# Inverse norms of VectorE placed at other points of its edge sorting, cold lists through DRAM in pairs, another order of the opening

**Profile.** How to read it: one execution, slowest core, us unless ns; L and a number is a source line. 1 busy time by engine, 2 the same in 40 slices (tenths; PEclk the granted TensorE clock), 3 DMA queues, 4 the chain that set the end, 5 groups by cost and what they waited for, 6 DMA issues and landing times.

```text
span 416.4 us, 6622 instructions
## 1 busy us (share of the span) xinstructions
PE 374.6 (90%) x2018; PEld 256.1 (61%) x2018; DVE 327.3 (79%) x1385; ACT 214.7 (52%) x418; POOL 215.6 (52%) x251
## 2 busy tenths in 40 slices
PE   4879999979994999797899999999995989996996
PEld 2735466537562565344598589567963746663996
DVE  0799999999915999977923998995935688849887
ACT  3565777853763676454201451344125275763980
POOL 3203162726322141201577777777877777789820
PEclk9898999995998899789989999999996899997899
DMA  6920000000091000002111100110112001200014
GB/s 249 395 82 2 1 2 1 2 2 1 9 133 20 2 1 0 2 0 28 11 8 10 9 9 9 8 9 9 9 8 11 9 7 8 9 7 0 0 39 166
DMA packets 14473, 13.36 MB, mean 32 GB/s; under 512 B 8667, under 2 KB 12515, under 8 KB 14054
## 3 DMA queue, kind: packets, MB, share of 16 engines
q1 hardware_dynamic: 10342, 11.64, 10.1%
q0 software_dynamic: 4096, 1.32, 5.1%
HBM read 10.42 MB, written 2.52 MB: 31 GB/s over the span
## 4 chain that ended last, share of the span: by engine, by line
DVE 35%; POOL 31%; PE 14%; issue 11%; DMA 5%; ACT 2%; SPq 1%; POOLq 0%; DVEq 0%; ACTq 0%
POOL G L581 31%; DVE work L1095 6%; DVE work L1091 6%; PE bank L813 6%; DVE work L1037 5%; DVE work L1033 5%; DMA work<-cold_d 3%; DVE half_k L1033 2%; DVE work L1151 2%; PE bank L743 2%; DVE work L1252 1%; DVE work L1284 1%; PE bank L631 1%; PE bank L699 1%; PE bank L639 1%
## 5 line engine op out<-in xcount | busy, mean ns | idle before, releaser
L581 POOL DMA_INDIRECT G<-feat_d,slot_s x128 | 132.6, 1036 | 46.7 <-issue 38.7
L928 ACT ACTIVATE hid<-bank,b_sb 128x512 f32<-128x512 f32 x64 | 43.0, 691 | 93.6 <-PE bank L687 93.6
L687 PE MATMUL bank<-xc,w_sb 128*128 128x512 f32 (+1 forms) x128 | 64.0, 628 | 7.8 <-ACT hid L928 7.8
L743 PE MATMUL bank<-work 128*128 128x512 f32 x128 | 69.5, 627 | 1.6 <-ACT work L897 0.7
L699 PEld LDWEIGHTS bank<-w_sb,hid 128*128 128x128 f32 x512 | 63.1, 199 | 10.9 <-issue 10.0
L699 PE MATMUL bank<-w_sb,hid 128*128 128x128 f32 x512 | 64.6, 284 | 0.0
L892 ACT ACTIVATE work<-bank 128x512 f32<-128x512 f32 x64 | 38.4, 602 | 24.1 <-PE bank L735 23.3
L709 PE MATMUL bank<-work 128*128 128x128 bf16 x396 | 47.4, 298 | 3.0 <-DVE work L1258 3.0
L709 PEld LDWEIGHTS bank<-work 128*128 128x128 bf16 x396 | 46.0, 117 | 3.9 <-DVE work L1258 3.2
L1252 DVE TENSOR_SCALAR work<-lo_b 128x264 bf16<-128x264 bf16 x192 | 30.6, 245 | 15.5 <-PE bank L709 14.8
L687 PEld LDWEIGHTS bank<-xc,w_sb 128*128 128x128 f32 x128 | 22.5, 199 | 31.1 <-ACT hid L928 18.3
(11 more groups left out here) (216 smaller groups left out, 597.2 us busy)
## 6 DMA issues: line engine op xcount, KB each, us to landing
work<-in_L_ffn_edge_index SPq DMA_DIRECT2D x2, 2048.0 KB, 12.2
x_sb<-in_x SPq DMA_DIRECT2D x4, 512.0 KB, 15.6
G<-feat_d,slot_s POOLq DMA_INDIRECT x128, 2.8
out<-x_sb SPq DMA_DIRECT2D x8, 256.0 KB, 2.2
work<-cold_d SPq DMA_DIRECT2D x8, 192.0 KB, 8.5
w_sb<-in_L_ffn_W SPq DMA_DIRECT2D x1, 512.0 KB
w_sb<-in_L_ffn_W SPq DMA_DIRECT2D x2, 256.0 KB
feat_d<-F SPq DMA_DIRECT2D x1, 280.0 KB, 6.3
```

Of the source, the lines that this page charges most:

```text
L581: pool.indirect_dma_start(out=G[:, g * S + i, :], out_offset=None, in_=feat_d[:, :], in_offset=bass.IndirectOffsetOnAxis(ap=slot_s[:, g, i ...
L687: mm(bank[f][:, :], w1_sb[:, e, f * P:(f + 1) * P], xc[:, bass.ds(j * CH, CH)], start=True, stop=True).then_inc(s_hid, 1)
L743: mm(bank[B_OUT + k2 % 2][:, :], tT[:, b * MT + m2, :], sim2[:, (i - LAG) % 4, :], start=(m2 == 0), stop=(m2 == MT - 1)).then_inc(s_out, 1)
L928: A(hid[:, e % 2, f, :], bank[f][:, :], ACT.Gelu, bias=b1_sb[:, e, f:f + 1]).then_inc(s_gelu, 1)
```

**Old kernel.**

| | before |
|---|---|
| time, median of 3 | 417.46 us |
| profiled execution | 418.4 us, span 416.4 us |
| TensorE busy | 374.6 us, 90% |
| VectorE busy | 327.3 us, 79% |
| ScalarE busy | 214.7 us, 52% |
| GpSimd busy | 215.6 us, 52% |
| mean granted TensorE clock | 0.939 of full |

**Computes.**

```python
x = x + conv_ref(ln_c(x), W, b)      # x: 4 x 128 x 32 x 32; ln_c: over the 128 channels
t = to_tokens(x)                     # 4 images x 1024 tokens of 128
t = t + ffn_ref(ln_t(t), ...)        # ln_t: over the 128 channels
x = from_tokens(t, x)

def conv_ref(x, W, b):               # per image, n and m over its 1024 places
    xn = xf / max(sqrt(sum_c xf*xf), EPS)
    sim = relu(einsum('bcn,bcm->bnm', xn, xn)) ** 2
    return einsum('bnm,bcm->bcn', sim, W @ x + b)

def ffn_ref(x, ...):                 # 524288 edges, 4 heads, 4 experts, top 2
    h = x @ W_gat                    # 16 features a token
    e = leaky_relu(a_src[src] + a_dst[dst])      # edges and self loops
    alpha = segment_softmax(e, dst)
    agg = segment_sum(h[src] * alpha, dst) + b_gat
    scores = mean over heads of layernorm(agg)   # 4 per token
    w = softmax(top_2(scores))
    return sum over experts of w * (gelu(x @ W1[e] + b1[e]) @ W2[e] + b2[e])
```

**Change tried.** Four things. The inverses stand at other points of VectorE's stream. The cold lists are written to DRAM and read back two blocks at a time, with a signal for each pair, instead of all eight after the last. In the opening the first units and low parts come before the pass over the source indices, the sum of the first squares before the transpose of W, and ScalarE squares before it copies for chunks 0 and 1 (the copy has a semaphore of its own now). The second image is loaded ahead of the target indices `dst`.

```diff
-        reads = ["wT", ("std1", 0), ("std1", 1)]
+        reads = [("std1", 0), "wT", ("std1", 1)]
         for k in range(J + 1):
             reads += [("std1", k + 2)] * (k + 2 < J) + [("std2", k - 1)] * (k >= 1) + ["b1"] * (k == 1)
         SMALLS = len(reads)
...
             load(w_sb[:, :], conv_w, s_w)
             load(cb_row[:, :], row(conv_b).to_broadcast([P, C]), s_cb)
             load(src_i, edges[0].rearrange("(p n) -> p n", p=P), s_src)
+            load(x_sb[:, HW:2 * HW], x_v[1], s_x[1])
             load(dst_i, edges[1].rearrange("(p n) -> p n", p=P), s_dst)
-            for b in range(1, BATCH):
+            for b in range(2, BATCH):
                 load(x_sb[:, b * HW:(b + 1) * HW], x_v[b], s_x[b])
             load(wg_sb[:, :], w_gat, s_wts)
             for d, a in ((asrc, att_src), (adst, att_dst)):
...
             load(b1_row[:, :], b1.rearrange("e (f p) -> (e f) p", p=P), s_wts)
             load(b2_row, b2.rearrange("(a e) c -> a (e c)", a=1).to_broadcast([3, EXPERTS * C]), s_wts)
 
-            sp.wait_ge(s_cold, 1)
-            sp.dma_start(cold_d.rearrange("k p s -> p k s"), cold).then_inc(s_coldw, 16)
-            sp.wait_ge(s_coldw, 16)
-            for k in range(BLOCKS):
-                sp.dma_start(listed[k * BP:(k + 1) * BP, :], cold_d[k:k + 1].rearrange("a p s -> a (p s)").to_broadcast([BP, BW])).then_inc(s_all, 16)
+            for i in range(BLOCKS // 2):
+                sp.wait_ge(s_cold, i + 1)
+                sp.dma_start(cold_d[2 * i:2 * i + 2].rearrange("k p s -> p k s"), cold[:, 2 * i:2 * i + 2, :]).then_inc(s_coldw, 16)
+                sp.wait_ge(s_coldw, 16 * (i + 1))
+                for k in (2 * i, 2 * i + 1):
+                    sp.dma_start(listed[k * BP:(k + 1) * BP, :], cold_d[k:k + 1].rearrange("a p s -> a (p s)").to_broadcast([BP, BW])).then_inc(s_all, 16)
 
             feat_v = feat_d.rearrange("(t p) f -> p t f", p=P)
             for i, (lo, hi) in enumerate(((0, T - QT), (T - QT, T))):
...
 
                 b_spread, b_t = ln1_banks(j)
                 pe.wait_ge(s_rec1, j + 1)
+                pe.wait_ge(s_xc1, j + 1)
                 spread(rnorm1, j, b_spread, ident_u, s_bc1)
                 if j >= 2:
                     pe.wait_ge(s_tTs, j)
...
             pe.wait_ge(s_const, CONSTS)
             center1(0)
             center1(1)
+            var_of(0, 0, s_sq1, s_var1)
             pe.wait_ge(s_w, 16)
             small_bank()
             nc.tensor.transpose(wT_ps, w_sb[:, :], ident[:, :]).then_inc(s_wT, 1)
-            var_of(0, 0, s_sq1, s_var1)
             var_of(0, 1, s_sq1, s_var1)
             spread1(0)
             spread1(1)
...
 
             def keep1(j):
 
+                if j >= 2:
+                    act.wait_ge(s_cen1, j + 1)
+                    act.wait_ge(s_var1, j - 1)
+                A(xc[:, j * CH:(j + 1) * CH], bank[ln1_banks(j)[0]][:, :], ACT.Copy).then_inc(s_xc1, 1)
+                if j >= 2:
+                    square1(j)
+
+            def square1(j):
+
                 act.wait_ge(s_cen1, j + 1)
-                b = ln1_banks(j)[0]
-                A(xc[:, j * CH:(j + 1) * CH], bank[b][:, :], ACT.Copy)
-                if j >= 2:
-                    act.wait_ge(s_var1, j - 1)
-                A(sq[:, j % 2, :], bank[b][:, :], ACT.Square).then_inc(s_sq1, 1)
+                A(sq[:, j % 2, :], bank[ln1_banks(j)[0]][:, :], ACT.Square).then_inc(s_sq1, 1)
 
             def keep2(j):
                 act.wait_ge(s_cen2, j + 1)
...
                 act.wait_ge(s_xn, j + 1)
                 A(xh[:, j * CH:(j + 1) * CH], xs[:, j % 2, :], ACT.Copy).then_inc(s_xh, 1)
 
+            square1(0)
             keep1(0)
+            square1(1)
+            std1_of(0)
             keep1(1)
             act.wait_ge(s_wT, 1)
             A(wT[:, :], wT_ps, ACT.Copy).then_inc(s_small, 1)
-            std1_of(0)
             std1_of(1)
             for j in range(2):
                 high_part(j)
...
                 dve.wait_ge(s_bc1, j + 1)
                 V.tensor_tensor(xs[:, j % 2, :], xc[:, n], bank[ln1_banks(j)[0]][:, :], ALU.mult).then_inc(s_xn, 1)
 
+            def source_keys(n):
+
+                chain(V.tensor_scalar(key[:, n], src_i[:, n], float(LAST), -1.0, ALU.min, ALU.mult))
+
             def low_part(j):
                 n = slice(j * CH, (j + 1) * CH)
                 dve.wait_ge(s_xh, j + 1)
...
             dve.wait_ge(s_const, CONSTS)
             inverse1(0)
             inverse1(1)
+            unit(0)
+            low_part(0)
+            unit(1)
+            low_part(1)
             dve.wait_ge(s_src, 16)
-            step(V.tensor_scalar(key, src_i, float(LAST), -1.0, ALU.min, ALU.mult))
-            unit(0)
-            unit(1)
-            low_part(0)
-            low_part(1)
+            source_keys(slice(0, EC))
             dve.wait_ge(s_dst, 16)
             chain(V.scalar_tensor_tensor(key, dst_i, -float(N), key, ALU.mult, ALU.add))
 
             take_valid(0)
-            take_valid(1)
             inverse1(2)
-            for i in range(2, 8):
+            for i in range(1, 7):
                 take_valid(i)
             inverse1(3)
-            for i in range(8, 10):
+            for i in range(7, 9):
                 take_valid(i)
             inverse2(0)
-            for i in range(10, 14):
+            for i in range(9, 12):
                 take_valid(i)
             inverse1(4)
-            take_valid(14)
+            for i in range(12, 15):
+                take_valid(i)
+            inverse2(1)
             take_valid(15)
-            inverse2(1)
             valid_fields()
+            inverse1(5)
 
             take_cold([0, 1])
-            inverse1(5)
+            inverse2(2)
             take_cold([2])
             list_keys()
-            inverse2(2)
             for k in range(0, BLOCKS, 2):
                 take_block(k)
-            V.sem_inc(s_cold, 1)
-            inverse1(6)
+                V.sem_inc(s_cold, 1)
+                if k == 2:
+                    inverse1(6)
+            inverse2(3)
             hot_fields()
             list_flags()
 
             dve.wait_ge(s_all, 16 * BLOCKS)
-            take_mine(0)
-            inverse2(3)
-            for c in range(2, 10, 2):
+            for c in range(0, 4, 2):
                 take_mine(c)
             inverse1(7)
-            for c in range(10, NB, 2):
+            for c in range(4, 12, 2):
+                take_mine(c)
+            inverse2(4)
+            for c in range(12, NB, 2):
                 take_mine(c)
             dve.wait_ge(s_d, done[0])
             chain(V.tensor_scalar(mine[:, :], mine[:, :], pbase[:, 0:1], None, ALU.subtract))
-            inverse2(4)
-            for g in range(GROUPS):
-                take_group(g)
+            take_group(0)
+            take_group(1)
             inverse2(5)
+            take_group(2)
+            take_group(3)
             fill_slots()
             slot_fields()
             group_flags()
```

More of the change, by code:

```diff
@@ L285, in build @@
         s_cen1, s_cen2 = sem("centered1"), sem("centered2")
+        s_xc1 = sem("centered_kept1")
         s_sq1, s_sq2 = sem("squared1"), sem("squared2")
```

**Predicted.** The prediction took the start of the gathers to bound the kernel: 8.5 us from the cold lists plus 3.5 us from VectorE's waits for TensorE make 12 us, so 405.5 us, within 401 to 413.

**Effect.** Faster: a run takes 1.1% less time than it did.

| | before | changed |
|---|---|---|
| time, median | 418.14 us (4 runs) | 412.0 us (4 runs, 411.63 to 413.21) |
| ratio | | 0.9886, 95% interval 0.9847 to 0.9926 |
| profiled execution | 418.4 us, span 416.4 us | 413.21 us, span 411.3 us |
| TensorE busy | 374.6 us | 370.7 us |
| VectorE busy | 327.3 us | 325.9 us |

The account below looks back on a forecast made before the run.

Parts of the forecast that it names:

- the start of the gathers sets the time: 128 gathers, from 200.94 us: the chain behind them has little slack, so what counts is how much earlier they start.
- the sum: Gathers, TensorE's experts and the end: 8.5 + 3.5 = 12 us earlier.
- 8.5 us for the cold lists: VectorE's 13.0 us stop: writing in pairs hides three quarters of the traffic, leaving 4 to 5 us; 8.5 us gained.
- TensorE's coming early would not count in full: TensorE before its spreads: may come over 20 us early, not all to be had since VectorE's own work comes next.
- An early TensorE gives most of these 3.9 us back: VectorE's waits for TensorE, 1.66 us at the inverse of 185.61 and 2.22 us at the last sum: 3.5 us counted.
- The opening is about even on VectorE: VectorE's opening: its integer pass only moves behind the units, so about no gain or loss.
- The way to the other side: VectorE waits for ScalarE's roots, last lists no earlier: gathers 3 to 5 us earlier, about 413.5 us; within 2%: 0.25.

**Why the prediction was wrong in size.**

The forecast was 405.5 us, 12 us faster; the kernel took 412.0 us, 4.8 us faster by the ratio (0.9886), near the upper end of the stated 401 to 413. The direction was right, and so was the view that the start of the gathers sets the time. One term of the sum, 8.5 us for the cold lists, was wrong by far.

**Main cause: the pairs of cold lists went to DRAM and back one after the other, and a write stood behind the reads of the pair before.** The step that failed is "with blocks written in pairs three quarters of that traffic hides behind sorting, and only the last pair's way, some 4 to 5 us after the filling work by my estimate, remains: about 8.5 us gained". VectorE's wait for the lists fell from 13.0 to 9.9 us (9.5 in a second profile of the changed kernel), 3.1 to 3.5 us and not 8.5. SyncE waits for each write before it reads it back, and only then takes the next pair: a round took up to 5.5 us against some 3 us of sorting a pair, and it grew longer as a write landed in 2.66 us with nothing ahead of it, but in 3.9 to 4.65 us behind reads. The last pair was ready at 115.8 us and was written from 120.25; the lists were there 14.2 us after the signal, where one write of everything needed 17.4.

The cause is shown by an edit: with only each write issued ahead of the earlier pair's reads the lists were there 9.0 us after the signal, and the kernel took 405.13 us, ratio 0.9717 (0.965 to 0.9783). VectorE's wait for the lists was then 4.67 us, inside the 4 to 5 us that the prediction had left for it: what it said of the pairs needs this order of issue, and the change did not have it. The time is 7.0 us less than the changed kernel's, where 7.2 were missing, and the intervals do not overlap. That it meets the forecast 405.5 us so closely is in part luck: 5.0 to 5.2 us of the gain are seen as the lists' earlier landing, the rest of the gathers' earlier start in the profiles is scatter between executions. The prediction counted the bytes that hide; it should have laid out the issuing engine's own waits in a row, which are in the diff.

**The start of the gathers sets the time, and mostly VectorE's stream sets that start: right in the main.** The first gather to the end was 214.0 to 216.5 us in all eight profiles, so a kernel's time is the start of its gathers and a constant, to within 2.5 us. For its last stretch the chain of waits runs through TensorE: in the kernel before from 173.05 to 190.06 us, in the changed one from 182.81 to 192.6. That TensorE's coming early would not count in full was right as well: with the places of the inverses changed alone the kernel took 416.64 us, ratio 0.9954 (0.9922 to 0.9986), though TensorE lost 13.5 us in stops before. They only moved: 13.3 us of stops in the changed kernel, 16.3 us with the places alone. Taking away the longest one in the changed kernel (6.13 us) gave 410.37 us, ratio 0.9855 (0.978 to 0.993), no gain that can be told from the changed kernel's, and a stop of 8.13 us at the next inverse.

**"An early TensorE gives most of these 3.9 us back", counted as 3.5 us: for the larger part.** VectorE's waits for TensorE and ScalarE at the end of the stage were 4.3 us (1.66, 0.43 and 2.22) and became 2.0 (1.61 and 0.43), in a second profile 1.2 (0.77 and 0.43), so 2.3 to 3.1 us came back. In all seven profiles with the new timetable these waits were 0 to 2.0 us, so this term was nearly of the right size. What remains follows from TensorE's own last stop: it stood 5.88 us for inverse2(6), the inverse of chunk 6's second layernorm, the granted clock was 0.50 of full (1.2 of 2.4 GHz) in the 5.2 us behind it, and the centring matmuls and the first four expert matmuls, which lie ahead of the last root, took 2.05 and 3.38 us where they had taken 1.10 and 1.88, 2.45 us more. The timeline of the changed kernel:

```profile
185.63 2.05 PE L634 MATMUL bank<-x_sb,center 128*128 128x512 f32 x2 [0.78 <-ACT G L874]
187.47 3.38 PE L691 MATMUL bank<-xc,w_sb 128*128 128x512 f32 x4
```

and of the kernel before:

```profile
191.69 1.10 PE L631 MATMUL bank<-x_sb,center 128*128 128x512 f32 x2 [0.78 <-ACT G L865]
192.63 1.88 PE L687 MATMUL bank<-xc,w_sb 128*128 128x512 f32 x4
```

**"The opening is about even on VectorE": right.** The sorting began at 25.0 to 26.7 us in three profiles with the old opening and at 25.5 to 27.3 us in five with the new one. With the old opening put back, and all else as changed, the kernel took 410.47 us, ratio 0.9867 (0.9792 to 0.9942), not to be told from 0.9886. Most of the loss of 2.3 us that the first profile suggests was that execution's: TensorE's first two sums of squares took 1.71 and 1.84 us there, and 0.99 to 1.36 and 1.02 in the other four profiles with the new opening, whose sorting began at 25.5 to 25.8 us.

**The way to the other side**, by which VectorE waits at inverses placed too early, the last lists land as late as before, the gathers start only 3 to 5 us earlier and the kernel takes 413.5 us, came nearer than the sum did: the gathers started 4.2 us earlier. Of its two reasons one held, that the last pair of lists lands about as late as before (129.98 us and 129.59; 127.98 in the second profile). The other did not happen: between the start of the sorting and the last inverse of all, VectorE waited for no root in the changed kernel.

By the ratios the gain parts about so. With the inverses' places alone it is 1.9 us. The pairs add 1.7 us with the new opening (with one write at the end put back the kernel took 413.82 us, ratio 0.9926) and 3.6 us with the old one. The opening brings 1.2 us with one write and costs 0.8 us with the pairs, so nothing that can be measured. These intervals overlap; only the kernel with each write issued ahead is clear of the changed kernel. How far the VectorE operations that some executions lengthen (below) blur each of these is not shown.

**What to carry to other kernels.**

Cutting a transfer into pieces hides it only as far as one round of the issuing engine, its own waits included, is no longer than the producer's time for a piece; here it was 4.0 to 5.5 us against 3. Write down, for each piece, signal, issue, landing and next issue; the waits show there. Issue the next piece's write before waiting for the last one's, with a semaphore for each. Stops of an engine with slack are no reserve: when they were taken away here, most came back at its next meeting with the engine that sets the pace (13.5 us before, 13.3 and 16.3 us after). So first find the stretch whose start moves the end one for one.

**What the runs showed of the hardware.**

A write of two blocks (24 KB) to DRAM landed in 2.66 us alone and in 3.9 to 4.65 us when the two reads of the pair before had been issued just ahead of it on the same queue. The Trainium skill says that on each DMA engine the descriptors of a row are consumed in ring order (DMA: Bandwidth & Descriptors, Queues, rings and completion order); by that rule the writes stand behind the reads, and the traces agree.

VectorE's operations with two tensors in SBUF vary with what GpSimd does. A pair of 128x256 SCALAR_TENSOR_TENSOR took 0.75 us at 161.78 us of one execution, with GpSimd idle, and 2.78 us at 150.10 us of the same execution, with two of GpSimd's TENSOR_TENSOR running back to back from 149.79. Eight of them were 3.0 us in one execution and 6.1 us in another of the same kernel. The Trainium skill has it that a VectorE instruction with two SBUF inputs contends with a GpSimd instruction that reads SBUF, for a port pair that is locked to one of them at a time (SBUF — State Buffer, Who interferes with whom); the durations here agree with that, and no run tests it by an edit. So a sorting stretch of 50 us differed by 3 us between executions, as much as some of the effects looked for.

TensorE's stops of 0.9 to 1.2 us left the granted clock at 1.00: the kernel with the writes ahead has four of them between 25 and 171 us and 1.00 in every stretch of it. Stretches of 19 or 20 us that held stops of 5.3 to 9.3 us showed 0.57 to 0.83; in the changed kernel it was 0.58 in the 4.5 us behind the stop of 6.13 us and 1.00 again from 140 to 145 us. Shorter stops cost clock too: behind the one of 2.88 us in the kernel before it was 0.56 in the next 7 us, from 92.95 to 100 us.
